# Second gnn block of a graph layer stack: edge sums with a one-hot stationary operand and two float32r message parts

**Profiler page.** One profiled execution on the slowest core, in us unless ns is written; L12 is line 12 of the kernel. 1 busy time (PEld: TensorE's weight loads), 2 busy tenths in 40 slices (PEclk: granted clock), 3 DMA queues, 4 the chain that ended last, 5 costly groups with the idle time before them and its releaser, 6 DMA issues. The chain is left out here.

```text
span 2460.5 us, 35289 instructions
## 1 busy us (share of the span) xinstructions
PE 2277.9 (93%) x12133; PEld 1471.8 (60%) x12133; DVE 1105.7 (45%) x2643; ACT 700.9 (28%) x1366; POOL 616.0 (25%) x625
## 2 busy tenths in 40 slices
PE   5798969999999999999999999999997896989998
PEld 4475547766766765566566576576653333567775
DVE  8733885545545546735325325335442223530102
ACT  0422333323333323225225135135201111112111
POOL 0463666506515520010100100101123442111110
PEclk9898989999999998999999999999989997979999
DMA  3122027517516533010110110110037646458885
GB/s 91 49 68 78 1 64 222 151 31 225 152 43 212 152 100 113 1 61 38 51 68 1 58 60 1 57 52 1 21 141 246 230 169 208 108 217 320 306 298 181
DMA packets 70260, 285.73 MB, mean 116 GB/s; under 512 B 19274, under 2 KB 19402, under 8 KB 62158
## 3 DMA queue, kind: packets, MB, share of 16 engines
q1 hardware_dynamic: 35771, 189.60, 22.0%
q0 software_dynamic: 32448, 91.31, 12.3%
q10 hardware_dynamic: 1872, 2.56, 0.4%
HBM read 407.54 MB, written 26.23 MB: 176 GB/s over the span
## 5 line engine op out<-in xcount | busy, mean ns | idle before, releaser
L86 PE MATMUL ps<-XT,W 128*128 128x250 f32 (+1 forms) x1200 | 335.4, 435 | 3.5 <-ACT XT L1420 1.6
L86 PEld LDWEIGHTS ps<-XT,W 128*128 128x128 f32 x1200 | 229.0, 193 | 106.4 <-issue 22.3
L1150 PE MATMUL ps<-XN,W 128*128 128x512 f32 x498 | 256.8, 598 | 2.6 <-ACT GT L1472 2.6
L1856 POOL TENSOR_TENSOR H<-H,RB 125x512 f32<-125x512 f32 x40 | 50.5, 1266 | 723.9 <-DVE XN L2179 611.6
L86 PE MATMUL ps<-W,HT 128*128 128x512 f32 (+1 forms) x312 | 141.5, 608 | 0.8 <-ACT HT L3293 0.5
L86 PEld LDWEIGHTS ps<-HT,W 128*128 128x128 f32 x1088 | 126.3, 195 | 8.8 <-issue 7.7
L86 PE MATMUL ps<-HT,W 128*128 128x128 f32 x1088 | 126.6, 278 | 0.8 <-DVE HT L3304 0.8
L2567 POOL DMA_INDIRECT result_rows<-KT,LOGC x61 | 61.9, 1016 | 257.0 <-DVE KT L3324 211.7
L1126 POOL DMA_INDIRECT XT<-node_rows,LOGC x81 | 77.3, 954 | 173.8 <-DMA node_rows<-V 122.2
L1288 PEld LDWEIGHTS ps<-P,QT 128*128 128x128 f32 x672 | 89.2, 194 | 44.5 <-issue 44.5
L1288 PEld LDWEIGHTS ps<-P,KT 128*128 128x128 f32 x672 | 88.1, 192 | 39.7 <-issue 39.7
(11 more groups left out here) (654 smaller groups left out, 4422.7 us busy)
## 6 DMA issues: line engine op xcount, KB each, us to landing
W<-in_L_ffn_Wgud SPq DMA_DIRECT2D x103, 896.0 KB
W<-in_L_ffn_w SPq DMA_DIRECT2D x36, 2048.0 KB, 7.9
W<-in_L_gnn_Wqkv SPq DMA_DIRECT2D x4, 3072.0 KB, 10.0
W<-in_L_gnn_W SPq DMA_DIRECT2D x5, 2048.0 KB, 14.4
H<-in_L_ffn_Wgud SPq DMA_DIRECT2D x11, 896.0 KB
XN<-in_L_ffn_Wgud SPq DMA_DIRECT2D x11, 896.0 KB
V<-in_L_ffn_Wgud SPq DMA_DIRECT2D x11, 896.0 KB
P<-in_L_ffn_Wgud SPq DMA_DIRECT2D x11, 896.0 KB
```

The source lines that it names most:

```text
L86: last = nc.tensor.matmul(out, lhs(k), rhs(k), start=(k == 0), stop=(k == nk - 1))
L1150: nc.tensor.matmul(b.ps[:, n % PR, :], b.EAT[:, t * 128:(t + 1) * 128], We[layer], start=True, stop=True)\
L1856: ins = nc.gpsimd.tensor_tensor(b.H[0:R, t, :], b.H[0:R, t, :], b.RB[0:R, at:at + D], ALU.add)
```

**Starting point.**

| | us |
|---|---|
| median of three runs | 2461.62 (2460.31 to 2463.12) |
| span of the profiled execution | 2460.5 |
| first layer's slots, first add to closing matmuls | 367.81 to 513.52 |
| second layer's slots | 560.51 to 707.19 |
| third layer's slots | 755.50 to 905.05 |

**Computes.**

```
h = x
for l in range(3):
    e = relu(h[src] + edge_attr @ We[l] + be[l])          # 10000 x 512, edge_attr is 10000 x 128
    agg = segment_sum(e, dst, num_segments=625)
    g = (1.0 + eps[l]) * h + agg
    g = relu(g @ W1[l] + b1[l]) @ W2[l] + b2[l]
    g = relu(g)
    h = layer_norm(g) * gamma[l] + beta[l]
return h @ Wf + bf
```

**Change tried.**

- The one-hot becomes the stationary operand and the messages the moving one: a slot's sum is now 512 columns wide into 125 partitions, and the sums come out as rows of nodes, not transposed.
- Both are of type float32r. The messages are split: ACT writes `high = relu(pre)` as float32r (a ring of `LR` = 4), DVE writes `low = max(pre, 0) - high` as float32r over the gathered rows, and PE adds both with two matmuls.
- The one-hots are made by ACT, four slots at a time: four `Abs(slot_dst - iota)` into `near` (one after each relu) and one `Relu(1 - near)` of 500 columns into `hot_r` (a ring of `HR` = 3 groups). DVE's comparison is gone.
- PE runs the edge products three slots ahead, not two.
- The 20 matmuls with the scaled identity are gone. After the loop DVE makes `V = (1 + eps) * H + sums` for each tile (`g_ready`), PE transposes it (`sums_turned`, four transposes a tile, float32), and ACT copies all five tiles to XT. The fifth tile's transposes stand behind the first of the four products of `first`.
- The float32r tensors lie at fixed addresses over P, LOGC, QT, KT and XT; the banks of the node transform change places.

```diff
-    NL, GR, HR, PR, G = 3, 12, 8, 3, 4
+    NL, GR, PR, G = 3, 12, 3, 4
+    HR, RG, LR = 3, 4, 4
...
         @block.tensor
...
+            def sums_turned(layer, t):
+                pe.wait_ge(s["g_ready"], T * layer + t + 1)
+                if t >= 3:
+                    wait_columns(pe, layer, t - 3)
+                for k in range(KD):
+                    last = nc.tensor.transpose(b.ps[:, t % 3, k * R:(k + 1) * R], b.V[0:R, t, k * 128:(k + 1) * 128],
+                                               b.ident[0:R, 0:R])
+                last.then_inc(s["gt_mm"], 1)
...
-                for t in range(PR - 1):
+                for t in range(PR):
                     edge_product(layer, t)
...
-                for t in range(T):
-                    pe.wait_ge(s["h_ready"], T * layer + t + 1)
-                    for k in range(KD):
-                        nc.tensor.matmul(sums[:, t * D + k * 128:t * D + k * 128 + R], b.H[0:R, t, k * 128:(k + 1) * 128],
-                                         eps_eye[layer], start=False, stop=False, skip_group_check=True)
                 for t in range(USED):
                     n = USED * layer + t
                     off = pe.value_load(b.slot_off[0:1, t:t + 1], min_val=0, max_val=(T - 1) * D)
-                    if t + PR - 1 < USED:
-                        edge_product(layer, t + PR - 1)
-                    pe.wait_ge(s["hot_ready"], n + 1)
-                    pe.wait_ge(s["relu_ready"], n + 1)
-                    for k in range(KD):
-                        last = nc.tensor.matmul(sums[:, k * 128:][:, bass.ds(off, R)],
-                                                edges[n % GR][:, k * 128:(k + 1) * 128], hot[n % HR], start=False,
-                                                stop=False, skip_group_check=True)
-                    last.then_inc(s["sum_mm"], 1)
+                    if t + PR < USED:
+                        edge_product(layer, t + PR)
+                    pe.wait_ge(s["hot_ready"], hot_groups * layer + t // RG + 1)
+                    pe.wait_ge(s["high_ready"], n + 1)
+                    one_hot = hot[(hot_groups * layer + t // RG) % HR][:, t % RG, :]
+                    nc.tensor.matmul(sums[:, bass.ds(off, D)], one_hot, high[n % LR], start=False, stop=False,
+                                     skip_group_check=True)
+                    pe.wait_ge(s["low_ready"], n + 1)
+                    nc.tensor.matmul(sums[:, bass.ds(off, D)], one_hot, low[n % GR], start=False, stop=False,
+                                     skip_group_check=True).then_inc(s["sum_mm"], 1)
...
+                for t in range(T - 1):
+                    sums_turned(layer, t)
                 for t in range(3):
                     wait_columns(pe, layer, t)
                 for m in range(KD):
-                    first(layer, m, m, GA, 0)
+                    first(layer, m, (3, 4, 5, 2)[m], GA, 0)
+                    if m == 0:
+                        sums_turned(layer, T - 1)
...
         @block.scalar
...
+            def distance(layer, g, a):
+                q = hot_groups * layer + g
+                if q >= 2 and a == 0:
+                    act.wait_ge(s["hot_ready"], q - 1)
+                nc.scalar.activation(near[q % 2][:, a, :], b.iota[:, 0:R], ACT.Abs, scale=-1.0,
+                                     bias=b.slot_dst[:, RG * g + a:RG * g + a + 1]).then_inc(s["near"], 1)
...
+                nc.scalar.activation(hot[q % HR], near[q % 2], ACT.Relu, scale=-1.0, bias=1.0).then_inc(s["hot_ready"], 1)
...
-                    nc.scalar.activation(edges[n % GR], edges[n % GR], ACT.Relu).then_inc(s["relu_ready"], 1)
+                    if n >= LR:
+                        act.wait_ge(s["sum_mm"], n - LR + 1)
+                    nc.scalar.activation(high[n % LR], edges[n % GR], ACT.Relu).then_inc(s["high_ready"], 1)
+                    if t // RG + 1 < hot_groups:
+                        distance(layer, t // RG + 1, t % RG)
+                        if t % RG == RG - 1:
+                            one_hots(layer, t // RG + 1)
...
-                for t in range(0, T, 2):
-                    act.wait_ge(s["closed"], T * layer + t + 1)
-                    nc.scalar.activation(b.XT[:, :, t * R:(t + 1) * R], tile_sums(t), ACT.Copy).then_inc(s["xt_act"], 1)
+                for t in range(T):
+                    act.wait_ge(s["gt_mm"], T * layer + t + 1)
+                    nc.scalar.activation(b.XT[:, :, t * R:(t + 1) * R], turned_sums(t), ACT.Copy).then_inc(s["xt_act"], 1)
...
         @block.vector
...
+            def low_part(n):
+                dve.wait_ge(s["high_ready"], n + 1)
+                v.scalar_tensor_tensor(low[n % GR], edges[n % GR], 0.0, high[n % LR], ALU.max, ALU.subtract)\
+                    .then_inc(s["low_ready"], 1)
...
-                    if n >= HR:
-                        dve.wait_ge(s["sum_mm"], n - HR + 1)
-                    v.tensor_scalar(hot[n % HR], b.iota[:, 0:R], b.slot_dst[:, t:t + 1], None, ALU.is_equal)\
-                        .then_inc(s["hot_ready"], 1)
                     dve.wait_ge(s["edge_mm"], n + 1)
                     dve.wait_ge(arrived[n % GR], 16 * (n // GR + 1))
                     v.tensor_tensor(edges[n % GR], edges[n % GR], b.ps[:, n % PR, :], ALU.add)\
                         .then_inc(s["pre_ready"], 1)
+                    if t:
+                        low_part(n - 1)
...
-                for t in range(1, T, 2):
+                low_part(USED * (layer + 1) - 1)
+                for t in range(T):
                     dve.wait_ge(s["closed"], T * layer + t + 1)
-                    v.tensor_copy(b.XT[:, :, t * R:(t + 1) * R], tile_sums(t)).then_inc(s["xt_dve"], 1)
+                    dve.wait_ge(s["h_ready"], T * layer + t + 1)
+                    v.scalar_tensor_tensor(b.V[0:R, t, :], b.H[0:R, t, :], b.g1_eps[0:R, layer:layer + 1],
+                                           b.ps[0:R, 3 + t, :], ALU.mult, ALU.add).then_inc(s["g_ready"], 1)
```

More of the change, by code:

```diff
@@ L15 @@
 F16 = mybir.dt.float16
+F32R = mybir.dt.float32r
 I32 = mybir.dt.int32
@@ L1007, in l1_gnn_block @@
     pf = b.P[:, :, :].rearrange("p t n -> p (t n)")
-    hot = [pf[:, 128 * u:128 * u + R] for u in range(HR)]
-    eps_eye = [pf[0:R, 1024 + 128 * i:1024 + 128 * i + R] for i in range(NL)]
-    zeros_f32 = pf[0:1, 1408:1664]
+    hot = [b.hot_r[:, u, 0:RG * R].rearrange("p (a n) -> p a n", a=RG) for u in range(HR)]
+    near = [pf[:, 1536 + 512 * u:1536 + 512 * u + RG * R].rearrange("p (a n) -> p a n", a=RG) for u in range(2)]
+    zeros_f32 = pf[0:1, 2560:2816]
+    high = [b.high_0[:, :], *(b.high_l[:, u, :] for u in range(3))]
+    low = [x[:, u, :] for x in b.low_r for u in range(4)]
+    hot_groups = NSLOT // RG
     zeros = zeros_f32.bitcast(BF16)
@@ L1038, in wait_columns @@
     def wait_columns(engine, layer, t):
-        if t % 2:
-            engine.wait_ge(s["xt_dve"], 2 * layer + t // 2 + 1)
-        else:
-            engine.wait_ge(s["xt_act"], 3 * layer + t // 2 + 1)
+        engine.wait_ge(s["xt_act"], T * layer + t + 1)
     with nc.Block(no_gpsimd_drain=True) as block:
@@ L1074, in _ @@
                     rows_stored(layer)
-                sp.wait_ge(s["relu_ready"], USED * layer + GR)
+                sp.wait_ge(s["high_ready"], USED * layer + GR)
                 if layer == 0:
@@ L1303, in _ @@
                     second(layer, t)
-                for m, bank in enumerate((4, 5, 0, 1)):
+                for m, bank in enumerate((0, 1, 4, 5)):
                     first(layer, m, bank, GB, 1)
@@ L1438, in _, with one_hots @@
                         .then_inc(s["std"], 1)
+            def distance(layer, g, a):
[4 more added lines that the diff above has]
+                                     bias=b.slot_dst[:, RG * g + a:RG * g + a + 1]).then_inc(s["near"], 1)
+            def one_hots(layer, g):
+                q = hot_groups * layer + g
+                act.wait_ge(s["near"], RG * (q + 1))
+                if g >= HR:
+                    act.wait_ge(s["sum_mm"], USED * layer + RG * (g - HR + 1))
+                elif layer:
+                    act.wait_ge(s["sum_mm"], USED * (layer - 1) + min(RG * (g - HR + hot_groups + 1), USED))
+                nc.scalar.activation(hot[q % HR], near[q % 2], ACT.Relu, scale=-1.0, bias=1.0).then_inc(s["hot_ready"], 1)
             act.wait_ge(s["cols_in"], 16 * (NL + 1))
             for layer in range(NL):
+                for a in range(RG):
+                    distance(layer, 0, a)
+                one_hots(layer, 0)
                 for t in range(USED):
@@ L3334 @@
          ("f_b1", 1), ("f_b2", 1)]
+FIRST_BYTE = 16512
 def build(nc, A, out, hb, route2, route3):
```

32 lines of the change are left out of this document (19 added, 13 removed).

**Predicted.** It took PE, busy 93% with slots of 1.75 us, as the bound, moving to POOL's gathers at 1.39. Slots 87.5 less and layer ends 8.4 more gave -79.1: 2461.6 to 2382 us, range 2350 to 2418.

**Effect.** The edit saved 2.9% of the run time.

| | before | after |
|---|---|---|
| median of the runs, us | 2461.0 (2458.2 to 2463.1) | 2388.7 (2385.5 to 2394.6) |
| span of the profiled execution, us | 2460.5 | 2383.8 |
| first add to closing matmuls, three layers, us | 145.7, 146.7, 149.6 | 115.0, 120.6, 126.7 |

The ratio of the times is 0.971 (95% interval 0.9694 to 0.9727): faster by 2.9%. The forecast of 2382 is 7 us short and the range holds the time. It is not right for the reasons it gave: the slot is another one, and costs that it left out make up the difference.

What follows compares the result with a forecast made beforehand.

Steps and rivals of the forecast that it cites:

- PE's slot: PE's work per slot: edge product 0.86 plus two float32r matmuls of 0.23, 1.32 us.
- the largest assumption: In PE's sums: a float32r matmul of 512 columns takes 0.23 us, from bfloat16 rows, not 0.86 as in float32.
- rival 4: PE's sums: a float32r part costs 0.86 like float32, slot 2.58, time 2673 us, slower; chance 0.05.
- DVE's part: DVE's work per slot: add 0.61 plus low part 0.67, one-hot gone, 1.28 us.
- POOL's part: POOL's gathers: pace 1.25 plus 0.14 stretch from DVE's low part, 1.39 us, the slowest engine and so the slot.
- rival 1: Slots: the low part doesn't disturb POOL, PE or DVE sets a slot of 1.30, time 2361 us; chance 0.27.
- A layer's slots: First add to closing matmuls, three layers: 354.5 us together against 442.0, so 87.5 less.
- The ten steps of DVE: Second layer: ten extra DVE steps, up to 0.80 us each, mostly covered; 2 us put for what sticks out.
- SP's weight loads keep their place relative to the slots and have over 100 us: SP's weight loads beside the slots: they move along with the slots and have ample time; no cost put.
- A layer's end: Closing matmuls to products: gap about 3.9 for 1.64, plus 0.5 for fifth-tile transposes; 2.8 us more a layer, 8.4 in all.
- ACT's part: ACT's work per slot: relu, Abs and a fourth of a 500-column relu, 1.11 us, hidden under the other engines.
- the second wait of PE for the low part: PE's wait in each slot before the low matmul: priced at nothing while DVE is at least half a slot ahead.

Runs made afterwards that it cites:

- flip_f32: Changed kernel with one-hot and message in float32, one exact matmul summing the unsplit message, no low part: 2448.7 us in one run.
- no_low_mm: Changed kernel with the low part still computed by DVE but its matmul left out, so sums lack it: 2385.1 us in one run.
- no_low_dve: Changed kernel with DVE's low part left out and PE summing the high part twice (sums wrong): 2371.9 us in one run.
- w12_pieces: Changed kernel with SyncE's in-layer loads (four rows, W1 and W2) cut into 12 pieces, one every five slots: 2376.4 us.
- pool_adds_later: Changed kernel with POOL's row additions at the end of its gathers waiting until the layer's transposes are made: 2385.2 us.

**Why the prediction was right, and where it was wrong.**

That the forecast of 2382 came within 7 us of 2388.7 is luck: a slot that was too long stood in for stops that weren't in the sum.

- **PE's slot, 1.32: right**, the low matmul at 0.23 included. The choice between 0.23 and 0.86, called the largest assumption, came out at its lower end. The upper end was not run: flip_f32 measured a float32 product of this shape at 0.86, and two of them would have made the slot of 2.58 of rival 4.
- **DVE's part, 1.28: mis-sized.** Add and low part start 0.60 apart each way, 1.20 undisturbed (no_low_mm). I had 0.67 for the low part, from a row of another stage; why that row is longer was not looked into.
- **POOL's part, 1.39: the step that failed.** The issue is longer, but by 0.07 and not 0.14, and POOL then runs at PE's pace; where it is undisturbed it runs at 1.25 while the slot stays at 1.32. no_low_dve has the same slot with an undisturbed POOL. "The bound moves from PE to the gathers" was false; for the slot, rival 1 was right (1.30).
- **A layer's slots, 354.5: measured 362.3, by errors that cancel.** The slot was 0.07 too long, 246 times: -17.2. The ten steps of DVE cost 0.4 and not 2: -1.6. First slots and tail cost 9.3 and not 10.5: -1.2. Against these stand the stops: 17.7 behind SyncE's loads, 8.8 at POOL's additions, 1.3 at the sines: +27.8. Together +7.8.
- **"SP's weight loads keep their place relative to the slots and have over 100 us": the second step that failed.** It asked whether the load arrives in time, not what it does to the transfers beside it. The same load was in the kernel before, but there a gather every 1.25 us against a slot of 1.75 gains 0.5 us a slot; by slot 18 they were 8 to 9 us ahead in the first two layers and 4 in the third, and PE waited for none of the late landings, not even for the one of 12.2 us. With a slot of 1.32 they are 3, 1 and 0.1 us ahead in the three layers at slot 13, when the load goes out. I had written that the gathers start "with no lead", and the earlier trace rows had a landing of 12.2 us; the two were not put together. Rival 1 alone would have said 2361, and with 27.8 of stops it comes to 2389.
- **POOL's additions: not priced.** I looked for POOL's contention at the gathers, not at its other operations, though the additions held the one-hot for 5.97 us in the kernel before. w12_pieces and pool_adds_later take most of the first cost and all of the second away.
- **A layer's end, +2.8: right**, 2.7, 2.7 and 3.3; the gap is 4.00 for 3.9.
- **ACT's part and the second wait of PE for the low part: right**, both hidden in the middle of a layer. The wait opens where an add is late, where POOL's additions hold the low part, and at the sines, where the relu is late.

**What to carry to other kernels.**

When a loop gets faster, reprice the transfers beside it: what hid a slow landing was the lead that the slow loop gave. Move bulk loads off the point where the lead is smallest, or cut them into pieces; here that and the POOL additions moved behind the loop were worth 28 us (2388.7 to 2360.7), beside the 72 of the change itself. A sum that comes out right is no proof of its terms: look for the slot, the waits and the landings separately.

**What the runs showed of the hardware.**

- A float32r matmul of 512 columns takes 0.23 us, a float32 one 0.86; PE's slot is 1.09 with one part and 1.32 with two.
- One DVE operation with two SBUF inputs, whose record starts 0.19 us before those of five POOL additions, ended only after the fifth: 6.90 us for 0.68. It got no turn between two of them. A one-hot with one SBUF input was held in the same way, 5.97 us for 0.28; adds with one PSUM operand stayed at 0.69.
- At the same meeting of DVE and a gather's issue, once the issue is longer (1.02 for 0.95, single ones up to 1.46) and once the DVE operation (0.73 for 0.68).
- Matmuls of zeros of one row (bfloat16) kept PE busy for 12 us while the granted clock fell to 0.50; edge products (float32, 128 rows) in the same place kept it at 1.00.
- The Trainium skill ("DMA: Bandwidth & Descriptors", Issuing engines are not separate DMA queues) says that transfers of all engines run on the same 16 DMA engines and interleave. The landings agree: 7.9 us in the median beside SyncE's 3 MB, 3.7 from 600 to 630 us, without them, for gathers that POOL issued.
